# Graph attention on eight cores: the row of rho is read from SBUF instead of PSUM by the instructions that make DVE's weights

## The chip, the cores and the metric

One Trainium2 chip (trn2), all 8 cores; each core computes 1024 of the 8192 output rows from its own slice of the adjacency and the whole of x, and no core talks to another. The metric is device microseconds of the slowest core. The engines of a core are named as in the profile: PE (TensorE), DVE (VectorE), ACT (ScalarE), POOL (GpSimd) and SP (SyncE, which here only issues transfers).

## The reference

```
h = x @ W                                   # 8192 x 128
e[i,j] = leaky_relu(h[i]@a_src + h[j]@a_dst, 0.2)
valid = (adj > 0) & (h.sum(1) != 0)
att = softmax over valid j of e             # 0 where not valid
L = number of valid j in row i
attention = att * L where att >= 1e-4, else 0   # rows whose top is not over 1e-4: 0
out = layernorm(x + elu(h + attention @ h))
```

The kernel works with factors. With s the source term, d the target term of a node and K the largest d, the exponential of leaky_relu(s_i + d_j) is, up to a factor of the row and a factor D_j of the column, the larger of rho_i and b_j: rho is a number of the row, the smaller of 1 and exp(-0.8 (s_i + K)), and b_j is exp(0.8 (d_j - K)). So the unnormalised weight of an edge is q = max(rho_i, b_j) * mask, and D_j is multiplied into h_j (the tile hD). The threshold 1e-4 becomes a number tau_i of each row, with which q is compared.

## The kernel before, in words

The core's 1024 rows lie along the free axis in three chunks of 384, 384 and 256 (WIDTHS). The 8192 columns lie on the partitions, in 64 tiles of 128. A weight tile (c, j) is therefore 128 x 384 (or 256) in fp32, a piece of the large ring q_sb. Masks come from adjT in units of eight tiles, by DMAs that POOL issues (`load`, L435, L441); there are four slots, so unit n waits for the stats of unit n - 4. DVE turns a unit into 0 and 1 in place (`masks`, L677, L680).

For each chunk the work is: weights q; branches (ACT, L584, which of rho and b was the larger); row sums by small matmuls of mask and branch (PE `row_stats`, L1151, L1159); from them DVE's threshold tau (`threshold`, L808 to L828, on 128 x 2 or 128 x 3 elements); tau spread over all partitions by PE into PSUM (tau_ps); kept-weights, q times (q above its threshold); and the product of kept-weights with hD on PE (L1206), 64 tiles into acc_ps. Last come ELU (DVE, L864, L868) and layernorm.

Kept-weights are shared out by the pattern KEPT_TURNS: DVE makes one in a single operation (`kept`, L783: tau from PSUM, q from SBUF); for a tile of POOL's, ACT first makes `above` (L623) and POOL multiplies (L492: both inputs in SBUF). In chunk 0 POOL has three of five tiles, in chunk 1 every other one, in chunk 2 sixteen in all. POOL also multiplies h by D (`scale_h`, L483) in 16 steps, 12 of them in the first stage, splits two columns into bf16 parts early on (L391, L395), and makes four weight tiles of chunk 0 itself (POOLED, L501 and L505).

The order on each engine is written out by hand. First all 64 tiles of chunk 0 go through weights, branches and stats. Then, while chunk c is thresholded and multiplied, tile by tile, the weights, branches and stats of chunk c + 1 run some eight tiles ahead of the product (`weights_until`, L362); on DVE a step is one weight of chunk c + 1 and then, if the tile is DVE's, one kept-weight of chunk c. Every engine works its queue in order.

The change touches rho. ACT computes the whole row, spread over all partitions, into SBUF: rho_row (L552 for the first 384 columns, L556 and L559 for the rest). For chunk 0, DVE clamps it to 1 and writes it into the PSUM bank rho_ps[0] (L725); for chunks 1 and 2 ACT copies the piece into the banks in turn (`rho_copy`, L568, L573; before the weights of chunk 1 begin, and once those of chunk 0 that read the other bank are through). DVE's weights (`weights`, L751, the operation at L772) read rho from PSUM and the mask from SBUF. POOL, which makes its four from rho_row, clamps on its own.

Of the kernel before, what the change touches and what calls it, by code (L numbers as in the profile page):

```python
# [7 lines left out]
WIDTHS = (384, 384, 256)  # L8
# [5 lines left out]
def factored_attention(nc, flag, xT, x_own, adjT, W, a, out):  # L14
# [13 lines left out]
    ALU = mybir.AluOpType  # L28
# [5 lines left out]
    NT = N // P  # L34
# [3 lines left out]
    W0 = WIDTHS[0]  # L38
    ROW0 = [sum(WIDTHS[:c]) for c in range(NC)]
# [28 lines left out]
    POOLED = (20, 31, 42, 52)  # L68
    POOL_LEAD = 5
    SCALED_FIRST = 12  # L70
    RHO_AT = 10
    SPREAD_AT = 8

    REST_AT = {"negatives": (16, 18), "elu": (44, 48), "moments": (46, 50), "normalised": (56, 60)}
# [16 lines left out]
    with ctx:  # L91
# [3 lines left out]
        def sem(name):  # L95
            return nc.alloc_semaphore(name)
# [20 lines left out]
        b_col = sb("b_col", [P, NT])  # L117
# [88 lines left out]
        rho0_ready = sem("rho0_ready")  # L206
        rho_link = sem("rho_link")
        rho_rows_ready = sem("rho_rows_ready")
        rho_copied = sem("rho_copied")
        x_col_link = sem("x_col_link")  # L210
        rho_col_ready = sem("rho_col_ready")
        mask_done = sem("mask_done")
# [220 lines left out]
        @block.gpsimd  # L433
        def _(pool):
            def load(n):  # L435

                if n >= NM:

                    pool.wait_ge(stat_done, unit_end(n - NM))
                c = chunk_of(n)  # L440
                pool.dma_start(mask_unit(n), adjT[c][n - UNIT0[c]]).then_inc(adj_loaded[n % NM], 16)  # L441

            nc.gpsimd.memset(ones_col[:, :], 1.0).then_inc(ones_ready, 1)
            nc.gpsimd.memset(ident[:, :], 0.0).then_inc(consts_zeroed, 1)
            nc.gpsimd.memset(pick_d[:, :], 1.0).then_inc(consts_zeroed, 1)
            nc.gpsimd.memset(a3[:, 2:3], 1.0).then_inc(consts_ready, 1)
            nc.gpsimd.memset(eps_col[:, :], EPS).then_inc(consts_ready, 1)
            pool.wait_ge(consts_zeroed, 2)

            nc.gpsimd.affine_select(out=pick_d[:, :], in_=pick_d[:, :], compare_op=ALU.is_equal,  # L450
                                    fill=0.0, base=-1, pattern=[[0, P]], channel_multiplier=1)\
              .then_inc(consts_ready, 1)
            nc.gpsimd.affine_select(out=ident[:, :], in_=ident[:, :], compare_op=ALU.not_equal,
                                    fill=1.0, base=0, pattern=[[-1, P]], channel_multiplier=1)\
              .then_inc(consts_ready, 1)


            pool.wait_ge(x_loaded[NX - 2], 16)
            for n in range(NM):
                load(n)  # L460

            pool.wait_ge(b_ready, 1)
            nc.gpsimd.tensor_scalar(b_steep[:, :], b_col[:, :], -STEEP, None, ALU.mult)\
              .then_inc(steep_ready, 1)
            pool.wait_ge(D_valid, 1)

            nc.gpsimd.tensor_scalar(minus_D[:, :], D_col, -1.0, None, ALU.mult).then_inc(D_split, 1)
            three_parts(nc.gpsimd, pool, minus_D[:, :], 1, D_split)
            pool.wait_ge(E_ready, 1)
            nc.gpsimd.tensor_scalar(twice_E[:, :], E_col[:, :], 2.0, None, ALU.mult).then_inc(E_split, 1)  # L470
            three_parts(nc.gpsimd, pool, twice_E[:, :], 4, E_split)
            nc.gpsimd.tensor_copy(column(mask_parts, 0), valid[:, :]).then_inc(valid_copied, 1)

            pool.wait_ge(E_even_ready, 1)
            nc.gpsimd.tensor_scalar(E_steep[:, :], E_even[:, :], STEEPER, None, ALU.mult)\
              .then_inc(steep_ready, 1)

            def scale_h(g):

                tiles = slice(g * HB, (g + 1) * HB)  # L480
                pool.wait_ge(h_copied, g + 1)
                source = h_own if (g + 1) * HB <= NR else hD
                nc.gpsimd.tensor_tensor(hD[:, tiles, :], source[:, tiles, :],  # L483
                                        D_sb[:, tiles, :].broadcast_to([P, HB, F]), ALU.mult)\
                  .then_inc(h_scaled, 1)

            def kept(c, j):

                m = pools_before(c, j)
                place, _ = weights_of(c, j)  # L490
                pool.wait_ge(above_ready, m + 1)
                nc.gpsimd.tensor_tensor(place, place, above[:, m % NB, 0:WIDTHS[c]], ALU.mult)\  # L492
                  .then_inc(p_pool, 1)

            def weights(j):

                m = POOLED.index(j)
                place, _ = weights_of(0, j)
                if m == 0:
                    pool.wait_ge(rho_raw, 1)  # L500
                nc.gpsimd.tensor_scalar(place, rho_row[:, 0:W0], 1.0, b_col[:, j:j + 1], ALU.min,  # L501
                                        ALU.max).then_inc(at_least_b, 1)
                pool.wait_ge(at_least_b, m + 1)
                pool.wait_ge(mask_done, unit_of(0, j) + 1)
                nc.gpsimd.tensor_tensor(place, place, mask_of(0, j), ALU.mult).then_inc(q_pool, 1)  # L505

            loaded = NM

            for j in range(NT):
                if j + POOL_LEAD in POOLED:  # L510
                    weights(j + POOL_LEAD)
                if j % 3 == 2 and j // 3 < SCALED_FIRST:
                    scale_h(j // 3)
                if loaded < NU and j == unit_end(loaded - NM) + 1:
                    load(loaded)
                    loaded += 1
            for c in range(NC):
                for j in range(NT):
                    if loaded < NU and weights_until(c, j) >= unit_end(loaded - NM) + LOAD_AFTER:
                        load(loaded)  # L520
                        loaded += 1
                    if c == 0 and j % 4 == 0 and SCALED_FIRST + j // 4 < NH:
                        scale_h(SCALED_FIRST + j // 4)
                    if is_pools(c, j):
                        kept(c, j)

        @block.scalar
        def _(act):
# [36 lines left out]
            nc.scalar.activation(rho_inv[:, :], x_col[:, 1, :], ACT.Exp, scale=1 - ALPHA)\  # L565
              .then_inc(rho_col_ready, 1)

            def rho_copy(c):  # L568
                act.wait_ge(rho_rows_ready, 1)
                if c >= 2:  # L570

                    act.wait_ge(q_done, (c - 1) * NT - len(POOLED))
                nc.scalar.copy(rho_ps[c % 2][:, 0:WIDTHS[c]],  # L573
                               rho_row[:, ROW0[c]:ROW0[c] + WIDTHS[c]]).then_inc(rho_copied, 1)

            def branches(c, j):

                n = branches_before(c, j)
# [48 lines left out]
            for j in range(NT):  # L627
                if j % 3 == 1 and j // 3 < NH:
                    h_copy(j // 3)
                if not is_direct(0, j):  # L630
                    branches(0, j)
                if j == DIRECT_COPY_AT:
                    act.wait_ge(direct_done, 1)
                    nc.scalar.copy(direct_row[:, :], k_ps[0:1, 0:WIDTHS[0]]).then_inc(direct_copied, 1)
                if j == RHO_AT:
                    rho_copy(1)
            made, shown = NT, 0
            for c in range(NC):
                for j in range(NT):
                    for g in range(made, weights_until(c, j - 1)):  # L640
                        branches(g // NT, g % NT)
                        if g == NT + TAU_AFTER + 1:
                            tau_copy(0)
                        if g == NT + RHO_AT:
                            rho_copy(2)
                    made = weights_until(c, j - 1)
                    if c + 1 < NC and j == TAU_AT[c] + 2:
                        tau_copy(c + 1)
                    if c and j == OUT_AT:
                        out_copy(c - 1)  # L650
                    due = min(NC * NT, c * NT + j + 1 + OVER_LEAD)
                    for g in range(shown, due):
                        if is_pools(g // NT, g % NT):
                            over(g // NT, g % NT)
                    shown = due
# [20 lines left out]
        def _(dve):  # L676
# [7 lines left out]
            for b in range(NH):  # L684
                if b == NH - 3:
# [36 lines left out]
            nc.vector.tensor_tensor(E_col[:, :], D_col, b_col[:, :], ALU.mult).then_inc(E_ready, 1)  # L722

            dve.wait_ge(rho_raw, 1)
            nc.vector.tensor_scalar(rho_ps[0][:, 0:W0], rho_row[:, 0:W0], 1.0, None,  # L725
                                    ALU.min).then_inc(rho0_ready, 1)


# [22 lines left out]
            def weights(c, j):  # L751
# [5 lines left out]
                if j == 0:  # L757
                    if c == 0:
                        dve.wait_ge(rho0_ready, 1)
                    else:  # L760
                        dve.wait_ge(rho_copied, c)
                place, first = weights_of(c, j)
                last = first + WIDTHS[c] // GW - 1
                if NG - NGX <= last < NG:
# [2 lines left out]
                if last >= NG:  # L767
# [2 lines left out]
                    c_old = max(k for k in range(NC) if GRAN0[k] <= old)  # L770
                    dve.wait_ge(mm_done, c_old * NT + (old - GRAN0[c_old]) * GW // WIDTHS[c_old] + 1)
                nc.vector.scalar_tensor_tensor(  # L772
                    out=place, in0=rho_ps[c % 2][:, 0:WIDTHS[c]], scalar=b_col[:, j:j + 1],
                    in1=mask_of(c, j), op0=ALU.max, op1=ALU.mult).then_inc(q_done, 1)

            def kept(c, j):
# [576 lines left out]
```

## Time and profile before

| what | us |
|---|---|
| median of three runs | 241.26 |
| the runs | 241.2, 241.26, 241.84 |
| span of the profiled execution, slowest core (core 3) | 240.9 |
| spans of the eight cores | 235.8 to 240.9 |

The time of a run is that of its slowest core on the device. The span is that of the profiled execution from the first instruction to the last on one core; the profiled execution has no time of its own beside it, so the span is set against the median of the runs, 0.36 us above it. Busy time of an engine is the union of its instructions. An instruction that waits for a semaphore doesn't count as busy; one that has been issued and is held inside the engine does, and looks longer.

### The profile page before, as it was taken

Reading aid. Unit: us, or ns where it says so; the run is one execution under the profiler, and the core shown is the slowest. Engines: PE = TensorE matmul, PEld = TensorE weight load, DVE = VectorE, ACT = ScalarE, POOL = GpSimd, SP = SyncE. Lnnn points to the kernel's source line nnn. Section 1 sums busy time; section 2 is a strip of 40 time slices with the busy share of each in tenths; the row PEclk is TensorE's granted clock in tenths of the full one; section 3 lists DMA queues with packets and bytes.
Section 4 is the critical chain, followed back from the end, with each engine's and each line's share of the span. In section 5 each row is a group of like instructions: output and inputs, shape, how many; then the busy total and the mean of one; then the engine's idle time right before and its main releaser. Section 6 shows DMA issues by size and latency. Waiting matters only on the chain.

```text
span 240.9 us, 4709 instructions; the slowest of 8 cores (235.8 to 240.9 us)
## 1 busy us (share of the span) xinstructions
PE 209.2 (87%) x1672; PEld 135.7 (56%) x1672; DVE 198.7 (82%) x453; ACT 159.7 (66%) x326; POOL 123.3 (51%) x160
## 2 busy tenths in 40 slices
PE   8799877899998259999999979999999889999900
PEld 7123377796545135565665645665665447888800
DVE  0254499999975999999999999999999777999560
ACT  2234359999656489899999959988999425810020
POOL 1003048788531219977878845866766725900000
PEclk9999958979999558999999999999999979999975
DMA  4987998469969991666565414645500002000100
GB/s 99 295 295 112 145 151 137 77 112 146 138 103 162 156 165 14 122 131 115 97 126 103 65 27 87 95 82 87 90 2 3 0 0 87 0 4 0 65 7 27
DMA packets 5646, 22.46 MB, mean 93 GB/s; under 512 B 880, under 2 KB 1392, under 8 KB 5616
## 3 DMA queue, kind: packets, MB, share of 16 engines
q0 software_dynamic: 3456, 16.78, 43.3%
q1 hardware_dynamic: 2160, 5.31, 7.2%
q8 instruction: 15, 0.25, 0.4%
q14 instruction: 15, 0.12, 0.2%
HBM read 38.34 MB, written 0.52 MB: 161 GB/s over the span
## 4 chain that ended last, share of the span: by engine, by line
PE 42%; DVE 23%; DMA 14%; issue 8%; ACT 5%; POOL 4%; SPq 2%; DVEq 0%; ACTq 0%
PE acc_ps L1206 30%; DVE q_sb L772 10%; DMA mask<-in_adjT 8%; DMA q_sb<-in_xT 5%; PE acc_ps L1088 3%; DVE q_sb L783 3%; POOL q_sb L492 3%; DVE mask L680 3%; PE stat_ps L1151 3%; ACT branch L584 3%; PE stat_ps L1159 2%; PE tau_ps L1166 2%; PE o_ps L1088 1%; SPq L405 1%; DVE tau_sb L808 1%
## 5 line engine op out<-in xcount | busy, mean ns | idle before, releaser
L1206 PE MATMUL acc_ps<-q_sb,hD 128*128 128x384 f32 (+1 forms) x384 | 123.6, 469 | 3.5 <-DVE q_sb L783 2.0
L584 ACT ACTIVATE branch<-q_sb,b_steep 128x384 bf16<-128x384 f32 (+1 forms) x178 | 94.4, 571 | 17.4 <-DVE q_sb L772 17.4
L492 POOL TENSOR_TENSOR q_sb<-q_sb,above 128x384 f32<-128x384 f32 (+1 forms) x86 | 77.0, 908 | 39.2 <-ACT above L623 38.1
L772 DVE SCALAR_TENSOR_TENSOR q_sb<-rho_ps,b_col,mask 128x384 f32<-128x384 f32 (+1 forms) x188 | 96.3, 558 | 0.2
L1206 PEld LDWEIGHTS acc_ps<-q_sb,hD 128*128 128x128 f32 x384 | 70.2, 193 | 37.8 <-POOL q_sb L492 10.4
L623 ACT ACTIVATE above<-tau_row,E_steep 128x384 bf16<-128x384 f32 (+1 forms) x86 | 49.0, 582 | 1.0 <-POOL q_sb L492 0.2
L1151 PEld LDWEIGHTS stat_ps<-mask_parts,mask 128*128 128x128 bf16 x512 | 29.0, 97 | 31.6 <-ACT branch L584 17.0
L1151 PE MATMUL stat_ps<-mask_parts,mask 128*128 128x7 bf16 (+1 forms) x512 | 31.8, 168 | 12.1 <-ACT branch L584 10.2
L783 DVE SCALAR_TENSOR_TENSOR q_sb<-tau_ps,E_even,q_sb 128x256 f32<-128x256 f32 (+1 forms) x74 | 35.2, 516 | 1.4 <-ACT tau_row L592 1.4
L441 POOL DMA_DIRECT2D mask<-in_adjT x24 | 17.2, 717 | 32.8 <-DMA q_sb<-in_xT 16.7
L680 DVE TENSOR_SCALAR mask<-mask 128x3072 bf16<-128x3072 bf16 (+1 forms) x24 | 23.7, 989 | 7.4 <-DMA mask<-in_adjT 7.3
L1159 PE MATMUL stat_ps<-branch_parts,branch 128*128 128x6 bf16 x470 | 28.9, 166 | 0.0
L688 DVE TENSOR_REDUCE row_tops<-q_sb 3x1 f32<-3x512 f32 x16 | 10.6, 672 | 17.1 <-ACT q_sb L544 17.1
L1159 PEld LDWEIGHTS stat_ps<-branch_parts,branch 128*128 128x128 bf16 x470 | 23.5, 96 | 0.0
L783 DVE SCALAR_TENSOR_TENSOR q_sb<-rho_ps,E_even,q_sb 128x384 f32<-128x384 f32 x32 | 19.0, 604 | 0.0
L483 POOL TENSOR_TENSOR hD<-hD,D_sb 128x512 f32<-128x512 f32 x14 | 14.5, 1041 | 1.8 <-ACT hD L538 1.7
L1088 PE MATMUL acc_ps<-W_sb,q_sb 128*128 128x128 f32 x88 | 14.8, 324 | 0.0
L1088 PEld LDWEIGHTS acc_ps<-W_sb,q_sb 128*128 128x128 f32 x88 | 13.1, 229 | 1.4 <-issue 1.3
L1111 PE MATMUL acc_ps<-q_sb,Wa 128*3 128x512 f32 x22 | 12.5, 662 | 1.3 <-DMA q_sb<-in_xT 1.3
L544 ACT COPY q_sb<-acc_ps 3x512 f32<-3x512 f32 x11 | 6.3, 575 | 11.0 <-PE acc_ps L1111 11.0
L1102 PEld LDWEIGHTS stat_ps<-ident,q_sb 3*128 3x128 f32 x64 | 5.0, 135 | 12.2 <-ACT q_sb L544 12.2
L1166 PE MATMUL tau_ps<-q_sb,D_sb 128*1 128x384 f32 x28 | 11.3, 484 | 0.0
(123 smaller groups left out, 123.1 us busy)
## 6 DMA issues: line engine op xcount, KB each, us to landing
mask<-in_adjT POOLq DMA_DIRECT2D x16, 768.0 KB, 9.8
q_sb<-in_xT SPq DMA_DIRECT2D x8, 512.0 KB, 11.2
mask<-in_adjT POOLq DMA_DIRECT2D x8, 512.0 KB, 5.8
q_sb<-in_x_own SPq DMA_DIRECT2D x1, 512.0 KB, 3.3
out_dram<-q_sb SPq DMA_DIRECT2D x2, 192.0 KB, 1.9
out_dram<-q_sb SPq DMA_DIRECT2D x1, 128.0 KB, 2.7
W_sb<-in_W SPq DMA_DIRECT2D x1, 64.0 KB, 1.9
a<-in_a SPq DMA_DIRECT2D x2, 0.5 KB, 2.0
```

What stands on the lines that cost most here:

```text
L441: pool.dma_start(mask_unit(n), adjT[c][n - UNIT0[c]]).then_inc(adj_loaded[n % NM], 16)
L492: nc.gpsimd.tensor_tensor(place, place, above[:, m % NB, 0:WIDTHS[c]], ALU.mult)\
L584: nc.scalar.activation(branch[:, n % NV, 0:WIDTHS[c]], weights_of(c, j)[0], ACT.Sigmoid, bias=b_steep[:, j:j + 1], scale=STEEP).then_inc(b ...
L623: nc.scalar.activation(above[:, m % NB, 0:WIDTHS[c]], tau_row[:, c % 2, 0:WIDTHS[c]], ACT.Sigmoid, bias=E_steep[:, j:j + 1], scale=-STEEPER)\
L680: nc.vector.tensor_scalar(mask_unit(n), mask_unit(n), 0.0, None, ALU.is_gt)\
L772: nc.vector.scalar_tensor_tensor(out=place, in0=rho_ps[c % 2][:, 0:WIDTHS[c]], scalar=b_col[:, j:j + 1], in1=mask_of(c, j), op0=ALU.max, o ...
L783: nc.vector.scalar_tensor_tensor(out=place, in0=tau_ps[c % 2][:, 0:WIDTHS[c]], scalar=E_even[:, j:j + 1], in1=place, op0=ALU.is_le, op1=AL ...
L1088: last = nc.tensor.matmul(h_ps[g % NHB][:, t * F:(t + 1) * F], xT_sb[:, j * P:(j + 1) * P], W_sb[:, :], start=True, stop=True)
L1151: last = nc.tensor.matmul(stat[:, SK * i:SK * i + (1 if direct else 7)], m[:, i * P:(i + 1) * P], mask_parts[:, j, 0:1 if direct else 7], ...
L1159: last = nc.tensor.matmul(stat[:, SK * i + 1:SK * i + 7], branch[:, at, i * P:(i + 1) * P], branch_parts[:, j, :], start=False, stop=(j == ...
L1166: last_direct = nc.tensor.matmul(k_ps[0:1, 0:WIDTHS[0]], D_sb[:, j, :], weights_of(c, j)[0], start=(j == DIRECT[0]), stop=(j == DIRECT[-1]))
L1206: nc.tensor.matmul(acc_ps[c % 2][:, 0:WIDTHS[c]], hD[:, j, :], weights_of(c, j)[0], start=(j == 0), stop=(j == NT - 1)).then_inc(mm_done, 1)
```

## The change

All weights that DVE makes read rho_row in SBUF. The clamp of chunk 0 is written back into rho_row in place. ACT's two copies into PSUM, their semaphore and the wait before the second are gone; the weights of chunks 1 and 2 wait for ACT's last step on rho_row instead. POOL's own weights wait for the clamp and drop their min with 1.

```diff
-    RHO_AT = 10
...
-                    pool.wait_ge(rho_raw, 1)
-                nc.gpsimd.tensor_scalar(place, rho_row[:, 0:W0], 1.0, b_col[:, j:j + 1], ALU.min,
-                                        ALU.max).then_inc(at_least_b, 1)
+                    pool.wait_ge(rho0_ready, 1)
+                nc.gpsimd.tensor_scalar(place, rho_row[:, 0:W0], b_col[:, j:j + 1], None, ALU.max)\
+                  .then_inc(at_least_b, 1)
...
-            def rho_copy(c):
-                act.wait_ge(rho_rows_ready, 1)
-                if c >= 2:
-
-                    act.wait_ge(q_done, (c - 1) * NT - len(POOLED))
-                nc.scalar.copy(rho_ps[c % 2][:, 0:WIDTHS[c]],
-                               rho_row[:, ROW0[c]:ROW0[c] + WIDTHS[c]]).then_inc(rho_copied, 1)
-
...
-                if j == RHO_AT:
-                    rho_copy(1)
...
-                        if g == NT + RHO_AT:
-                            rho_copy(2)
...
-            nc.vector.tensor_scalar(rho_ps[0][:, 0:W0], rho_row[:, 0:W0], 1.0, None,
+            nc.vector.tensor_scalar(rho_row[:, 0:W0], rho_row[:, 0:W0], 1.0, None,
                                     ALU.min).then_inc(rho0_ready, 1)
...
-                        dve.wait_ge(rho_copied, c)
+                        dve.wait_ge(rho_rows_ready, 1)
...
                 nc.vector.scalar_tensor_tensor(
-                    out=place, in0=rho_ps[c % 2][:, 0:WIDTHS[c]], scalar=b_col[:, j:j + 1],
+                    out=place, in0=rho_row[:, ROW0[c]:ROW0[c] + WIDTHS[c]], scalar=b_col[:, j:j + 1],
                     in1=mask_of(c, j), op0=ALU.max, op1=ALU.mult).then_inc(q_done, 1)
```

## Rows read from the trace of the kernel before

**Rows 1.** The page: the span; busy time of each engine, share of the span, instructions.

```profile
span 240.9 us, 4709 instructions; the slowest of 8 cores (235.8 to 240.9 us)
...
PE 209.2 (87%) x1672; PEld 135.7 (56%) x1672; DVE 198.7 (82%) x453; ACT 159.7 (66%) x326; POOL 123.3 (51%) x160
```

**Rows 2.** Windows A, B, C and the rest: length, busy us (instructions) by engine, clock, DMA.

```profile
34.33:78.74 44.41, 40.35 (x492) 29.79 (x491) 39.73 (x70) 36.34 (x71) 28.03 (x39) 0.92 0.82 127
87.88:138.30 50.42, 48.90 (x448) 29.68 (x449) 50.21 (x92) 48.34 (x96) 42.14 (x45) 0.96 0.56 100
138.30:187.70 49.40, 47.49 (x379) 28.88 (x376) 48.52 (x118) 42.52 (x96) 31.55 (x36) 1.00 0.34 58
187.70:240.90 53.20, 39.61 (x182) 30.87 (x180) 37.33 (x118) 15.08 (x34) 15.16 (x22) 0.89 0.07 22
```

**Rows 3.** Waits of DVE in A: engine line, waited for, us in total, times, longest.

```profile
DVE mask L680 <- DMA mask<-in_adjT: 4.6, 3, 2.7
```

**Rows 4.** The chain that ended last, in order of time: start us, us, what.

```profile
44.61 0.37 ACT rho_ps L573
...
67.91 9.93 DMA mask<-in_adjT
...
89.00 4.33 PE acc_ps L1206 x8
...
97.33 2.69 PE acc_ps L1206 x8
```

**Rows 5.** Groups of DVE's instructions by form: names, shapes, count; busy us, mean ns; idle before.

```profile
L772 DVE SCALAR_TENSOR_TENSOR q_sb<-rho_ps,b_col,mask 128x384 f32<-128x384 f32 x124 | 68.5, 603 | 0.2
...
L783 DVE SCALAR_TENSOR_TENSOR q_sb<-tau_ps,E_even,q_sb 128x384 f32<-128x384 f32 x26 | 15.6, 602 | 0.0
...
L868 DVE SCALAR_TENSOR_TENSOR h_own<-h_own,q_sb 128x384 f32<-128x384 f32 x2 | 1.1, 558 | 0.1
...
L725 DVE TENSOR_SCALAR rho_ps<-rho_row 128x384 f32<-128x384 f32 x1 | 0.6, 561 | 0.0
```

**Rows 6.** Windows A, B, C with L772, DVE's weights, alone: length, busy us (count).

```profile
34.33:78.74 44.41, 31.24 (x58) 0.92 0.82 127
87.88:138.30 50.42, 32.63 (x59) 0.96 0.56 100
138.30:187.70 49.40, 26.99 (x62) 1.00 0.34 58
```

**Rows 7.** Timeline of DVE at 189 us: start us, us, engine, line, operation.

```profile
190.04 0.83 DVE L811 TENSOR_TENSOR tau_sb<-tau_sb,sums 128x2 f32<-128x2 f32 x1
190.91 0.83 DVE L813 TENSOR_TENSOR tau_sb<-tau_sb,rho_inv 128x2 f32<-128x2 f32 x1
191.67 0.15 DVE L814 TENSOR_SCALAR tau_sb<-tau_sb 128x2 f32<-128x2 f32 x1
...
191.99 0.16 DVE L818 TENSOR_TENSOR tau_sb<-tau_sb 128x2 f32<-128x2 f32 x1
```

**Rows 8.** Timeline of POOL at 189 us.

```profile
188.20 3.53 POOL L492 TENSOR_TENSOR q_sb<-q_sb,above 128x384 f32<-128x384 f32 x4
```

**Rows 9.** Timeline of DVE at 128 us.

```profile
128.06 0.94 DVE L680 TENSOR_SCALAR mask<-mask 128x3072 bf16<-128x3072 bf16 x1
```

**Rows 10.** Timeline of POOL at 128 us.

```profile
128.18 3.49 POOL L492 TENSOR_TENSOR q_sb<-q_sb,above 128x384 f32<-128x384 f32 x3
```

**Rows 11.** Windows A, B, C with L441, POOL's issues of mask loads, alone.

```profile
34.33:78.74 44.41, 4.63 (x7) 0.92 0.82 127
87.88:138.30 50.42, 6.07 (x7) 0.96 0.56 100
138.30:187.70 49.40, 3.59 (x5) 1.00 0.34 58
```

**Rows 12.** Windows B and C with L783, the kept-weights of DVE, alone.

```profile
87.88:138.30 50.42, 14.44 (x24) 0.96 0.56 100
138.30:187.70 49.40, 18.02 (x30) 1.00 0.34 58
```

More of the change, by code:

```diff
@@ L208, in factored_attention @@
         rho_rows_ready = sem("rho_rows_ready")
-        rho_copied = sem("rho_copied")
         x_col_link = sem("x_col_link")
```

## The prediction

> **What bounds the kernel now.** I read the page's head first, then the engines' busy time by stage, then single operations. The head shows PE busiest and DVE close behind, with POOL at half the span [rows 1]. That is an average over unlike stages, so the second view cuts the span at four places [rows 2]. Stage A (34.33 to 78.74 us) makes the weights of chunk 0; stage B (87.88 to 138.30) multiplies chunk 0 while chunk 1's weights are made; stage C (138.30 to 187.70) does the same one chunk later; after it no more weights are made. In B, DVE is busy 50.21 of 50.42 us and PE 48.90; in C, DVE 48.52 of 49.40 and PE 47.49. So B and C are bound by DVE, with PE 1.5 and 1.9 us behind it: DVE that slows is paid in full, DVE that speeds up meets PE almost at once. A is mixed: DVE is busy 39.73 of 44.41 us, and all its idle time, 4.6 us, is a wait for mask loads [rows 2, 3]. On the chain that load, issued at 67.91, takes 9.93 us [rows 4]; POOL issues it once the stats of tile 39 are done, so it hangs on DVE's weights of that tile, some 7 us upstream.
>
> **The change, part by part.** *The operand.* Of the 192 weight tiles POOL makes four; each of DVE's 188 is one instruction with rho in PSUM and the mask in SBUF, and the change gives it two SBUF tensors. Alone that should be cheaper: a weight of 384 columns takes 603 ns, and the same operation with both tensors in SBUF, the ELU's last step, 558 ns [rows 5]. I take 45 ns for every weight, the 256-wide ones too. There are 58 in A, 59 in B, 62 in C [rows 6] and 9 between A and B.
>
> *What it sets free.* The clamp at L725 writes SBUF instead of PSUM. Its 561 ns [rows 5] bound the gain; I take 0.1 us. ACT's two copies of rho go. Of the first 0.37 us is on the chain, at 44.61 us [rows 4]; I take 0.4, and nothing for the other, since ACT has time left in a longer B. The waits that move cost nothing: row 0's release stays the clamp, the other rows are ready before stage A's first ten weights are done, and POOL's first own weight starts only later, behind its scaling of h. POOL's weight loses one of two scalar operations in an instruction; nothing is taken.
>
> *What two SBUF tensors cost beside POOL.* This is the large term. At 189 us DVE runs its threshold, instructions on 128x2 elements, while POOL runs its products back to back: four in 3.53 us, 0.88 each [rows 7, 8]. The DVE instructions with two SBUF tensors, L811 and L813, take 0.83 us each. The next one, L814, reads one tensor and takes 0.15 us, and L818, with two tensors and POOL now idle, takes 0.16. L811 starts at 190.04, just behind a POOL product's start at 189.96, and ends at 190.87, when that product ends. So a DVE instruction with two SBUF tensors waits for POOL's whole instruction, less about its own 0.16 us. The lock holds the other way too: DVE's mask comparison at 128.06 runs 0.94 us, and POOL's three products from 128.18 take 3.49 us instead of 2.65 [rows 9, 10]. The kept-weights of DVE, with one tensor in PSUM, aren't held: 26 of them beside POOL still average 602 ns [rows 5].
>
> No row shows a *scalar_tensor_tensor* with two SBUF tensors beside a reading POOL: the two ELU steps ran when POOL was through. The Trainium skill, SBUF — State Buffer, "Who interferes with whom", speaks against the change here: any DVE instruction with two SBUF inputs contends with a GpSimd instruction that reads SBUF, the later one waiting for all of the first. By that the new weights are held as L811 is; without it the sum below is bounded by nothing at one end and by this price at the other. I take the price of the L811 row, as the nearest in kind: same engine, same partner, two SBUF tensors.
>
> So weights and POOL's reading instructions run one after the other. DVE's own kept-weights can still run beside POOL; mask comparisons could not before either. POOL's DMA issues work on no SBUF tensor of their own as input, so I leave them out of its time [rows 2, 11].
> - A: DVE 39.73 less 58 x 0.045 is 37.1; POOL 28.03 less 4.63 of DMA issue is 23.4, in 39 less 7, 32 instructions. In sequence 60.5 us; the last 0.16 us of each POOL instruction is given back, 5.1, so 55.4, against 44.41: **+11.0**. Ends: +16.1 with nothing given back, +4 if about half of POOL's time fell into DVE's waits or between its weights.
> - B: DVE 50.21 less 2.7 is 47.5; POOL 42.14 less 6.07 is 36.1 in 38 instructions. In sequence 83.6. Given back: 0.16 x 38, 6.1, and of the 24 kept-weights, 14.44 us [rows 12], the half. POOL asks mid-weight, gets its turn when that weight ends, and of five weights two are followed by a kept-weight, which hides 0.6 us of POOL; hence about half. 83.6 - 6.1 - 7.2 = 70.3 against 50.42: **+19.9**. Ends +33.2 (nothing hidden) and +12.7 (all kept-weights hidden).
> - C: DVE 48.52 less 2.8 is 45.7; POOL 31.55 less 3.59 is 28.0 in 31 instructions. In sequence 73.7; less 5.0, less half of 18.02 [rows 12], 59.7 against 49.40: **+10.3**. Ends +24.3 and +1.3.
> - Afterwards DVE makes no weights, and that stretch keeps its length.
>
> 11.0 + 19.9 + 10.3 - 0.5 = +40.7 us. The profiled span is 240.9, the median of three runs 241.26; the 0.36 us around the span is kept. 240.9 + 40.7 + 0.4 = **282 us**. The ends of the three stages alone give 18 and 73.6 us, so 259 to 315.
>
> What is late next: DVE's weights release ACT's branches, these PE's stats, and PE's stats the next mask load on POOL, queued behind POOL's products, which now wait for DVE in turn. PE becomes the waiting engine in B and C, idle by some 20 and 12 us.
>
> **The rivals.** *No exclusion for this instruction* (the other side). If the weights, with a bf16 mask as the second tensor, don't take the port that POOL reads by, only the 45 ns stay. The place is B and C: DVE gains 2.7 and 2.8 us there, PE lets 1.5 and 1.9 through; 9 x 0.045 is 0.4 between the stages, and 0.5 from the copies: -4.3, so 237 us. It decides wherever a weight beside a POOL product keeps under 0.6 us. For it: no row shows this instruction held. Against it: two different instructions were held, and their like ran in 0.16 us as soon as POOL was idle [rows 7]. The Trainium skill, VectorE: DVE Perf Modes, "Rules for kernel authors", would have an operand that many operations read copied out of PSUM first; by that rule the time would come out here. Chance 5%.
>
> *Held for part only.* The port might change hands inside an instruction that is long on both sides; the held rows are of two columns, which wait to their end in either case. At half the price, +20, so 261 us. Against it: the mask comparison, 0.94 us long, cost POOL 0.84 us, nearly all of it [rows 9, 10]. 10%.
>
> *PE's clock falls as well.* PE would wait a quarter of B and C. The first eight products after the idle stretch before 89 us took 4.33 us, at the lower of the two levels, against 2.69 later [rows 4]: 0.2 us more for each record. If all of B and C, about 112 records each, ran at the lower level, that is 23 us a stage; B's 21 us of PE idle nearly hides it, C's 12 us doesn't: about +13, so 295 us. Against it: a PE that is late is busy throughout, and in B and C, where PE already falls idle now and then, the granted clock is 0.96 and 1.00 [rows 2]. 8%.
>
> *The change doesn't do what it says:* the diff leaves no weight on PSUM, so no chance is put there.
>
> **How the numbers follow.** The sum as worked out has 77%, the three rivals 5, 10 and 8. The range goes from 260 to 312: it takes in the half-price and clock cases and nearly all between the ends, and leaves out the rival on the other side and the extreme in which nothing is hidden. A measurement of this kernel tells 0.3%, about 0.7 us, from no change. Faster by more: 0.04; within: 0.01; slower: 0.95, all cases but the first rival.
>
> **What would show it.** In the profile of the changed kernel the weights' line should average about 0.8 to 1.1 us instead of 0.6, with DVE still busy throughout B and C, and single weights ending with POOL's products; POOL's products should average over 1.1 us; kept-weights should stay at 0.60. Weights before POOL's first and after its last product, or in gaps of POOL, should take about 0.56. B should last about 70 us, C 60, A 55, and the end from PE's last chunk on stay as it is. PE's clock should stay high. Weights at 0.56 beside POOL's products would refute the main step; held weights with a stage no longer would show that another engine hid it; a mean PE clock under 0.8 in B or C would bring in the third rival.

## The result, and the profile after

The changed kernel takes 287.67 us (median of four runs, 287.27 to 289.34) against 241.23 for the kernel before: 1.1938 times as long, 95% interval 1.1875 to 1.2001, or 46 us. The forecast was 282, with a range of 260 to 312. Line numbers below are those of the changed kernel: L758 are DVE's weights, L769 its kept-weights, L666 the mask comparisons, L490 POOL's products. In some executions of a kernel the cores of one die show a lower granted clock than the others and take longer; no such execution is set against the rest here, so the second one of "One stage undone", first kernel (270.26 us), is left out below.

The head of the page of the changed kernel:

```profile
span 286.0 us, 4706 instructions; the slowest of 8 cores (283.5 to 286.0 us)
...
PE 228.3 (80%) x1672; PEld 140.2 (49%) x1672; DVE 249.0 (87%) x453; ACT 165.6 (58%) x324; POOL 135.7 (47%) x160
```

Against [rows 1], DVE is busy 50 us longer, PE only 19 and POOL 12; the span has grown by 45. The stages, cut at the same events as in [rows 2] (first weight; first weight behind the mask load of chunk 1; first kept-weight; last kept-weight of chunk 0; last one ahead of the row sums of chunk 2), with the columns of [rows 2]:

```profile
34.42:88.22 53.80, 42.07 (x473) 30.54 (x472) 52.95 (x71) 36.78 (x69) 37.66 (x40) 0.85 0.67 105
97.56:169.25 71.69, 59.57 (x464) 33.08 (x464) 71.66 (x94) 52.24 (x96) 46.56 (x46) 0.89 0.41 69
169.25:233.30 64.05, 53.09 (x381) 28.64 (x379) 63.74 (x118) 43.97 (x96) 30.64 (x35) 0.97 0.24 42
233.30:286.00 52.70, 38.52 (x164) 30.18 (x160) 37.77 (x118) 14.64 (x33) 14.65 (x21) 0.88 0.07 22
```

A grew from 44.41 to 53.80 us, B from 50.42 to 71.69, C from 49.40 to 64.05; the rest shrank from 53.20 to 52.70, and the gap between A and B grew by 0.2. So the whole loss lies in the three stages in which weights are made. In B and C DVE is idle for 0.03 and 0.31 us; PE is busy for 59.57 and 53.09 us of them.

DVE's groups by form:

```profile
L758 DVE SCALAR_TENSOR_TENSOR q_sb<-rho_row,b_col,mask 128x384 f32<-128x384 f32 x124 | 100.8, 863 | 0.0
L758 DVE SCALAR_TENSOR_TENSOR q_sb<-rho_row,b_col,mask 128x256 f32<-128x256 f32 x64 | 41.0, 676 | 0.0
...
L769 DVE SCALAR_TENSOR_TENSOR q_sb<-tau_ps,E_even,q_sb 128x384 f32<-128x384 f32 x26 | 15.7, 605 | 0.0
...
L711 DVE TENSOR_SCALAR rho_row<-rho_row 128x384 f32<-128x384 f32 x1 | 0.4, 353 | 0.0
```

The weights went from 603 to 863 ns, the kept-weights, which keep an operand in PSUM, from 602 to 605. Before the change no weight on any of the eight cores took longer than 0.62 us, with POOL at work beside them; now single ones of the slowest core take up to 3.26 us in A, 1.39 in B and 1.44 in C. Windows of the weights alone in A, B and C; under them those of the mask comparisons alone in B and C, first after the change and then before it:

```profile
34.42:88.22 53.80, 44.80 (x58) 0.85 0.67 105
97.56:169.25 71.69, 51.96 (x59) 0.89 0.41 69
169.25:233.30 64.05, 39.49 (x62) 0.97 0.24 42
```

```profile
97.56:169.25 71.69, 9.54 (x7) 0.89 0.41 69
169.25:233.30 64.05, 8.59 (x7) 0.97 0.24 42
```

```profile
87.88:138.30 50.42, 7.51 (x7) 0.96 0.56 100
138.30:187.70 49.40, 5.67 (x7) 1.00 0.34 58
```

Weights are busy 13.6 us longer in A, 19.3 in B and 12.5 in C [rows 6]; mask comparisons 2.0 and 2.9 us longer in B and C. In B the two together are the whole +21.3 us. The same at single instructions, DVE's timeline near 130 us and then POOL's:

```profile
128.39 1.13 DVE L758 SCALAR_TENSOR_TENSOR q_sb<-rho_row,b_col,mask 128x384 f32<-128x384 f32 x2
...
129.97 2.97 DVE L758 SCALAR_TENSOR_TENSOR q_sb<-rho_row,b_col,mask 128x384 f32<-128x384 f32 x3
132.87 0.60 DVE L769 SCALAR_TENSOR_TENSOR q_sb<-tau_ps,E_even,q_sb 128x384 f32<-128x384 f32 x1
133.40 1.45 DVE L758 SCALAR_TENSOR_TENSOR q_sb<-rho_row,b_col,mask 128x384 f32<-128x384 f32 x2
```

```profile
130.22 2.31 POOL L490 TENSOR_TENSOR q_sb<-q_sb,above 128x384 f32<-128x384 f32 x2 [2.70 <-ACT above L613]
132.99 0.91 POOL L490 TENSOR_TENSOR q_sb<-q_sb,above 128x384 f32<-128x384 f32 x1 [0.46 <-ACT above L613]
133.84 0.59 POOL L439 DMA_DIRECT2D mask<-in_adjT  x1
```

While POOL is idle two weights take 1.13 us. POOL starts a product at 130.22, inside the first of the next three, and its two products take 2.31 us where two unhindered ones took 1.76 [rows 8]; the three weights take 2.97 us. At 132.99 POOL takes its turn beside the kept-weight of 132.87, which is not held, and the two weights behind it lose 0.3 us. This is the alternation that the prediction described. Unheld weights show too, eight in a row with POOL reading nothing, in DVE's timeline near 83 us. The second line is from the kernel before, with rho in PSUM:

```profile
83.12 4.31 DVE L758 SCALAR_TENSOR_TENSOR q_sb<-rho_row,b_col,mask 128x384 f32<-128x384 f32 x8
...
70.88 4.28 DVE L772 SCALAR_TENSOR_TENSOR q_sb<-rho_ps,b_col,mask 128x384 f32<-128x384 f32 x8
```

4.31 us for eight: 0.53 apart, 0.60 long. That is no shorter than with rho in PSUM, 4.28 us for eight and 603 ns for one [rows 5].

### The profile page after: what moved, and what is told of

It is laid out like the page before. It is cut to its first block, busy times and chain, and to the rows that moved or that the text cites. A ratio compares the mean times of both kernels' runs of the same rounds, so it can differ in the third digit from the quotient of the medians.

```text
span 286.0 us, 4706 instructions; the slowest of 8 cores (283.5 to 286.0 us)
## 1 busy us (share of the span) xinstructions
PE 228.3 (80%) x1672; PEld 140.2 (49%) x1672; DVE 249.0 (87%) x453; ACT 165.6 (58%) x324; POOL 135.7 (47%) x160
## 4 chain that ended last, share of the span: by engine, by line
DVE 39%; PE 37%; issue 9%; POOL 6%; ACT 4%; DMA 2%; SPq 0%; DVEq 0%; ACTq 0%
PE acc_ps L1192 26%; DVE q_sb L758 25%; DVE mask L666 5%; DVE q_sb L769 4%; PE acc_ps L1097 4%; POOL q_sb L490 3%; DMA q_sb<-in_xT 2%; PE o_ps L1097 2%; ACT branch L574 2%; ACT above L613 2%; PE stat_ps L1088 2%; PE stat_ps L1137 1%; POOL mask_parts L389 1%; PE stat_ps L1145 1%; POOL rest L393 1%
## 5 line engine op out<-in xcount | busy, mean ns | idle before, releaser
L1192 PE MATMUL acc_ps<-q_sb,hD 128*128 128x384 f32 (+1 forms) x384 | 136.2, 495 | 14.2 <-DVE q_sb L769 10.8
L758 DVE SCALAR_TENSOR_TENSOR q_sb<-rho_row,b_col,mask 128x384 f32<-128x384 f32 (+1 forms) x188 | 141.7, 800 | 0.0
L574 ACT ACTIVATE branch<-q_sb,b_steep 128x384 bf16<-128x384 f32 (+1 forms) x178 | 97.9, 573 | 60.3 <-DVE q_sb L758 57.7
L490 POOL TENSOR_TENSOR q_sb<-q_sb,above 128x384 f32<-128x384 f32 (+1 forms) x86 | 81.0, 953 | 71.5 <-ACT above L613 71.3
L1192 PEld LDWEIGHTS acc_ps<-q_sb,hD 128*128 128x128 f32 x384 | 71.5, 201 | 59.5 <-DVE q_sb L769 23.6
L1137 PE MATMUL stat_ps<-mask_parts,mask 128*128 128x7 bf16 (+1 forms) x512 | 34.2, 169 | 27.9 <-ACT branch L574 21.0
L769 DVE SCALAR_TENSOR_TENSOR q_sb<-tau_ps,E_even,q_sb 128x256 f32<-128x256 f32 (+1 forms) x74 | 35.3, 518 | 1.6 <-ACT tau_row L582 1.6
L1145 PE MATMUL stat_ps<-branch_parts,branch 128*128 128x6 bf16 x470 | 30.5, 166 | 0.0
L439 POOL DMA_DIRECT2D mask<-in_adjT x24 | 14.8, 616 | 31.6 <-DMA q_sb<-in_xT 16.6
L666 DVE TENSOR_SCALAR mask<-mask 128x3072 bf16<-128x3072 bf16 (+1 forms) x24 | 28.5, 1189 | 0.0
L481 POOL TENSOR_TENSOR hD<-hD,D_sb 128x512 f32<-128x512 f32 x14 | 18.6, 1340 | 2.7 <-ACT hD L536 2.7
L769 DVE SCALAR_TENSOR_TENSOR q_sb<-rho_ps,E_even,q_sb 128x384 f32<-128x384 f32 x32 | 19.1, 606 | 0.0
L1074 PEld LDWEIGHTS acc_ps<-W_sb,q_sb 128*128 128x128 f32 x88 | 13.6, 238 | 1.3 <-issue 1.3
## 6 DMA issues: line engine op xcount, KB each, us to landing
q_sb<-in_xT SPq DMA_DIRECT2D x8, 512.0 KB, 10.7
```

Source lines behind the costliest of these rows:

```text
L574: nc.scalar.activation(branch[:, n % NV, 0:WIDTHS[c]], weights_of(c, j)[0], ACT.Sigmoid, bias=b_steep[:, j:j + 1], scale=STEEP).then_inc(b ...
L666: nc.vector.tensor_scalar(mask_unit(n), mask_unit(n), 0.0, None, ALU.is_gt)\
L758: nc.vector.scalar_tensor_tensor(out=place, in0=rho_row[:, ROW0[c]:ROW0[c] + WIDTHS[c]], scalar=b_col[:, j:j + 1], in1=mask_of(c, j), op0= ...
L769: nc.vector.scalar_tensor_tensor(out=place, in0=tau_ps[c % 2][:, 0:WIDTHS[c]], scalar=E_even[:, j:j + 1], in1=place, op0=ALU.is_le, op1=AL ...
L1074: last = nc.tensor.matmul(h_ps[g % NHB][:, t * F:(t + 1) * F], xT_sb[:, j * P:(j + 1) * P], W_sb[:, :], start=True, stop=True)
L1137: last = nc.tensor.matmul(stat[:, SK * i:SK * i + (1 if direct else 7)], m[:, i * P:(i + 1) * P], mask_parts[:, j, 0:1 if direct else 7], ...
```

## The experiments

**Theory:** a weight whose two tensors lie in SBUF waits for a POOL instruction that reads SBUF, and the reverse. **Rivals:** rho in SBUF is slow by itself or beside any SBUF traffic; the lower clock of PE costs part of it; the stages are bound together, so that the cost can't be told apart by place. The kernel before was run again beside the experiments, on the same chip each time: beside the first four it took 241.2 us, beside the next four 241.45 and beside the last two, in a single run, 242.98.

### POOL writes, but doesn't read

```diff
-                nc.gpsimd.tensor_tensor(place, place, above[:, m % NB, 0:WIDTHS[c]], ALU.mult)\
-                  .then_inc(p_pool, 1)
+                nc.gpsimd.memset(place.bitcast(bf16), 0.5).then_inc(p_pool, 1)
```

> The changed kernel, but POOL's kept-weights are not multiplied: POOL fills the tile with a constant (a write without any read, over twice as many half-size elements so that it lasts somewhat like the product). Left out: the threshold of POOL's tiles. Theory (a weight with two SBUF tensors waits for a POOL instruction that reads SBUF): in stages B and C the weights go back to 0.60 and 0.47 us beside POOL, B to about 50 us and C to about 50, stage A stays at 53.8, where POOL's reads of h are untouched; the time falls from 287.7 to about 252 us. Rival (rho in SBUF is slow beside any work on SBUF, POOL's writes and PE's reads included): weights stay at 0.8 us and more, B and C keep at least half of their +21 and +15 us, the time stays over 265 us.

Measured: 251.28 us, ratio 1.0396 (1.0278 to 1.0514). Stages A, B, C, and DVE's and POOL's timelines near 122 us:

```profile
34.23:87.96 53.73, 43.06 (x473) 31.40 (x472) 52.88 (x71) 36.79 (x69) 37.71 (x40) 0.82 0.66 114
97.30:149.06 51.76, 49.82 (x461) 30.77 (x462) 51.56 (x93) 48.65 (x95) 36.23 (x45) 0.95 0.52 93
149.06:198.47 49.41, 48.36 (x383) 29.32 (x383) 48.50 (x118) 43.03 (x97) 25.72 (x36) 1.00 0.34 55
```

```profile
121.58 1.66 DVE L757 SCALAR_TENSOR_TENSOR q_sb<-rho_row,b_col,mask 128x384 f32<-128x384 f32 x3
...
123.70 1.13 DVE L757 SCALAR_TENSOR_TENSOR q_sb<-rho_row,b_col,mask 128x384 f32<-128x384 f32 x2
```

```profile
121.81 0.74 POOL L490 MEMSET q_sb<- 128x768 bf16 x1 [1.25 <-ACT above L612]
122.82 0.74 POOL L490 MEMSET q_sb<- 128x768 bf16 x1 [0.27 <-ACT above L612]
124.34 0.74 POOL L490 MEMSET q_sb<- 128x768 bf16 x1 [0.78 <-ACT above L612]
```

A keeps its 53.7 us, B is back at 51.8 and C at 49.4. POOL's writes of 0.74 us run beside weights that take 1.66 us for three, unheld. The write is 0.2 us shorter than the product, but the weights beside it show no part of a wait: from 111 us on, when POOL has made its last step on h, not one on any of the eight cores takes longer than 0.62 us. Ahead of that a few still do, up to 1.39 us: the weights of B are busy 34.27 us instead of 32.63, about as much as B's remaining 1.3 us over 50.42. The rival of any SBUF traffic falls: it takes a reading POOL instruction.

### No products on POOL, rho in PSUM and in SBUF

Both kernels, before and changed, with DVE making every kept-weight:

```diff
-    KEPT_TURNS = ("DPPDP", "DP", 8 * "DPDPD" + 24 * "D")
+    KEPT_TURNS = ("D", "D", "D")
```

> The kernel before, with all kept-weights made by DVE and none by POOL, so POOL reads SBUF only in stage A and for four steps on h afterwards. Both theories: DVE has 35 kept-weights of 0.53 us more in B and 31 in C, so the time rises from 241.2 by 34 to 42 us, to about 279 us. It is the base for the next kernel.

> The changed kernel, with all kept-weights made by DVE and none by POOL. Theory (weights wait for POOL's reads): without POOL's products the operand's place costs nothing in B and C; only stage A's +9 us stays, with 3 us for POOL's last three steps on h, so 9 to 13 us above the one with rho in PSUM. Rival (the operand in SBUF is slow by itself): 40 us or more above it, as in the kernels with POOL's products.

Measured: 275.03 us with rho in PSUM, less than the 279 expected; 287.65 with rho in SBUF, 12.6 more, where 9 to 13 were expected. Stages A, B, C of the one in PSUM, then of the one in SBUF:

```profile
33.47:78.01 44.54, 40.19 (x492) 29.57 (x491) 39.41 (x71) 36.19 (x71) 28.71 (x39) 0.92 0.84 127
88.14:157.56 69.42, 58.96 (x464) 28.70 (x464) 69.39 (x127) 36.38 (x61) 6.39 (x10) 0.94 0.42 73
157.56:220.68 63.12, 56.49 (x381) 27.52 (x381) 62.81 (x150) 31.87 (x65) 2.11 (x4) 0.97 0.26 43
```

```profile
35.60:89.32 53.72, 45.72 (x481) 34.07 (x479) 52.87 (x72) 37.40 (x70) 37.71 (x40) 0.79 0.67 112
99.64:169.28 69.64, 58.23 (x464) 27.75 (x464) 69.61 (x127) 36.12 (x60) 6.39 (x10) 0.97 0.40 69
169.28:232.65 63.37, 56.59 (x381) 27.30 (x381) 63.06 (x149) 31.99 (x65) 2.11 (x4) 0.97 0.25 42
```

B is 69.4 and 69.6 us, C 63.1 and 63.4: without POOL's reads the place of the operand makes no difference. A, where POOL still scales h, keeps its cost, 53.72 against 44.54, 9.2 us; the 2.1 us by which A starts later on the one core, at 35.60 instead of 33.47, are no cost of the operand, as the start of A lies between 31.5 and 35.6 us on the cores of the second kernel and between 32.3 and 34.3 on those of the first. And the second kernel is as fast as the changed one (287.67): with rho in SBUF, handing 86 of the 192 kept-weights to POOL gains nothing that shows, while in PSUM it was worth 275.03 - 241.2, some 34 us.

### PE kept busier

```diff
+                if c < 2:
+                    if c == 0 and j == 0:
+                        pe.wait_ge(rho_raw, 1)
+                    ones = ones_col[:, :].broadcast_to([P, P])
+                    nc.tensor.matmul(rho_ps[0][:, 0:P], ones, ones, start=True, stop=True)
```

> The changed kernel, with one extra 128x128 matmul after each product of chunks 0 and 1 into a bank that nobody reads, so that PE is busier and its clock should be granted in full in stage B (it was 0.89 there). Theory (DVE is never idle in B and C, so PE's clock costs nothing): the time stays within 1 us of the changed kernel's. Rival (the lower clock costs part of the +46 us): the clock in B goes to 0.96 or more and the time falls by 3 to 10 us.

Measured: 287.81 us (287.37 to 287.96), ratio 1.1904 (1.1803 to 1.2005). Stages B and C:

```profile
97.68:169.33 71.65, 64.32 (x575) 46.44 (x576) 71.61 (x92) 52.34 (x96) 46.41 (x46) 0.97 0.40 70
169.33:234.03 64.70, 62.16 (x502) 44.88 (x501) 63.87 (x120) 44.70 (x97) 31.11 (x36) 1.00 0.24 42
```

The granted clock rises from 0.89 to 0.97 in B and from 0.97 to 1.00 in C; B lasts 71.65 us instead of 71.69, C 64.70 instead of 64.05. On the other cores it rises too, from between 0.87 and 0.93 in B to between 0.94 and 1.00. The clock did fall in the changed kernel, and in B and C it cost nothing that shows: a PE that waits for DVE has the time. A, where the clock fell from 0.92 to 0.85, has no filler; there DVE has 0.85 us of idle time, none of it a wait for PE.

### One stage undone

Rho of chunk 1 alone back in PSUM, copied there by ACT as before the change:

```diff
-                    out=place, in0=rho_row[:, ROW0[c]:ROW0[c] + WIDTHS[c]], scalar=b_col[:, j:j + 1],
+                    out=place, in0=(rho_ps[1][:, 0:WIDTHS[1]] if c == 1 else
+                                    rho_row[:, ROW0[c]:ROW0[c] + WIDTHS[c]]),
+                    scalar=b_col[:, j:j + 1],
```

> The changed kernel, with rho of chunk 1 alone copied into PSUM by ACT again and read there; chunks 0 and 2 stay in SBUF. Chunk 1's weights are made in stage B. Theory (the cost is made where weights and POOL's reads meet, stage by stage): B goes back from 71.7 to about 51 us, A stays at 53.8 and C at 64 us; the time is about 267 us. Rival (a stage that is freed only passes the wait on to the next, or the stages are bound together): C grows by over 5 us, or B stays over 60 us.

Measured: 267.76 us, one run. Stages A, B, C:

```profile
34.51:88.60 54.09, 43.84 (x473) 32.23 (x472) 53.24 (x72) 37.15 (x70) 37.01 (x40) 0.79 0.63 111
97.92:149.10 51.18, 50.00 (x462) 30.67 (x463) 50.36 (x92) 48.98 (x96) 42.47 (x46) 0.95 0.56 94
149.10:213.36 64.26, 52.79 (x383) 28.41 (x382) 63.80 (x120) 44.19 (x96) 30.77 (x36) 1.00 0.24 42
```

Rho of chunk 0 alone back in PSUM; the clamp writes there again, and POOL's own weights clamp by themselves:

```diff
-                    out=place, in0=rho_row[:, ROW0[c]:ROW0[c] + WIDTHS[c]], scalar=b_col[:, j:j + 1],
+                    out=place, in0=(rho_ps[0] if c == 0 else rho_row)[:, ROW0[c]:ROW0[c] + WIDTHS[c]],
+                    scalar=b_col[:, j:j + 1],
```

> The changed kernel, with rho of chunk 0 alone clamped into PSUM again and read there, and POOL's own weights clamping by themselves as before; chunks 1 and 2 stay in SBUF. Theory: stage A goes back from 53.8 to about 44.5 us, B and C stay at 71.7 and 64; the time is about 278 us. Rival (stage A waits for mask loads in any case, and the loads take what is gained): A stays over 50 us, the time over 284 us.

Measured: 276.45 us (275.7 to 277.22), ratio 1.146 (1.1382 to 1.1538). Stages A, B, C:

```profile
33.84:78.17 44.33, 39.06 (x484) 28.71 (x482) 39.60 (x70) 35.71 (x69) 28.86 (x39) 0.91 0.88 125
87.34:158.99 71.65, 59.14 (x463) 32.26 (x464) 71.62 (x92) 52.26 (x96) 46.48 (x46) 0.91 0.41 73
158.99:223.29 64.30, 52.24 (x381) 28.09 (x380) 63.84 (x119) 44.27 (x96) 30.77 (x36) 1.00 0.24 42
```

Each undone stage goes back to its length before the change, 51.2 and 44.3 us, and the other two keep theirs to 0.3 us. The stages don't hide or pass on each other's cost; 19.9 us return with chunk 1 and 11.2 with chunk 0, and what is left, 46.4 - 31.1 = 15.3, is close to C's +14.65. Chunk 2 alone was not put back.

### The scalar of a weight

```diff
-                    out=place, in0=rho_ps[c % 2][:, 0:WIDTHS[c]], scalar=b_col[:, j:j + 1],
+                    out=place, in0=rho_ps[c % 2][:, 0:WIDTHS[c]], scalar=0.5,
```

and the same in the changed kernel, on rho_row.

> The kernel before, with the number 0.5 in the place of the per-partition scalar b in DVE's weights. Left out: b in these weights. It measures where the 45 ns between a weight (603 ns, tensor in PSUM, scalar per partition) and the ELU step (558 ns, both in SBUF, a number as scalar) come from. If from the scalar: 384-wide weights at about 558 ns here and, unheld, in the next kernel. If from PSUM: 603 here, and the next kernel at 558. If from the bf16 mask: 603 in both.

> The changed kernel, with the number 0.5 in the place of b in DVE's weights, which leaves b out of them. Unheld weights, those between POOL's instructions, of 384 columns: about 558 ns if the scalar per partition or PSUM costs the 45 ns (the kernel before this one tells which), 603 if neither does. The held ones wait for POOL as in the changed kernel, so the time stays between 278 and 288 us.

Measured: 238.24 and 282.12 us, one run each. DVE's weights of 384 columns in the first, by form; then DVE's timeline on a core of the second, eight unheld weights:

```profile
L772 DVE SCALAR_TENSOR_TENSOR q_sb<-rho_ps,mask 128x384 f32<-128x384 f32 x124 | 61.2, 543 | 1.1 <-PE acc_ps L1206 1.0
```

```profile
78.25 3.83 DVE L758 SCALAR_TENSOR_TENSOR q_sb<-rho_row,mask 128x384 f32<-128x384 f32 x8
```

543 ns with a number and rho in PSUM, 603 with a scalar per partition. In SBUF eight weights with a number take 3.83 us, 0.47 apart, against 4.31 and 0.53 with the scalar above. So the scalar per partition costs 60 ns, and moving this operand from PSUM to SBUF nothing that can be seen. The ELU step from which the prediction took its 45 ns has a number as scalar.

### POOL's own weights

On the slowest core of the changed kernel the first instruction of each of POOL's four weights took 1.25 to 2.59 us, on that of the kernel before 0.58. The kernel with two scalar steps again, and one with a single step but with DVE's chunk 0 in PSUM:

```diff
-                nc.gpsimd.tensor_scalar(place, rho_row[:, 0:W0], b_col[:, j:j + 1], None, ALU.max)\
-                  .then_inc(at_least_b, 1)
+                nc.gpsimd.tensor_scalar(place, rho_row[:, 0:W0], 1.0, b_col[:, j:j + 1], ALU.min,
+                                        ALU.max).then_inc(at_least_b, 1)
```

> The changed kernel, with POOL's four own weights again in two scalar steps, min with 1 and max with b. In the changed kernel their first instruction took 1.25 to 2.59 us against 0.58 before. Theory (it waits while DVE's weights follow one another without a gap): 1.2 to 2.7 us here too, the time within 1 us of the changed kernel's. Rival (the form with one step is slow by itself): back to about 0.6 us, or 0.6 plus one weight.

> Rho of chunk 0 in PSUM for DVE, chunks 1 and 2 in SBUF, and POOL's four own weights in one scalar step from the row in SBUF, which isn't clamped to 1 here: that clamp is left out for these four tiles. Theory: with nothing of DVE's holding it but mask comparisons, POOL's one-step instruction takes 0.5 to 0.6 us. Rival (the form is slow by itself): 1.2 us or more in all four.

Measured: 287.89 and 277.68 us. POOL's instruction, shortest, median and longest of four in ns, with two steps beside weights in SBUF and then with one step beside weights in PSUM:

```profile
L499 POOL TENSOR_SCALAR q_sb<-rho_row,b_col x4: 572/1130/1928, 50.3 to 76.3; 128x384 f32<-128x384 f32 x4
```

```profile
L499 POOL TENSOR_SCALAR q_sb<-rho_row,b_col x4: 1246/1603/2038, 46.6 to 67.3; 128x384 f32<-128x384 f32 x4
```

Here my theory fell in its main point. With one step no instance is under 1.2 us even where DVE's weights don't hold it, so the form with one step is about 0.67 us slower by itself; with two steps the shortest is 0.57 us, and only what lies above that is put down to waiting for DVE. The kernel with rho of chunk 0 alone back in PSUM differs from the second of these two in this step alone, and settles it: with two steps the shortest took 0.57 to 0.59 us on each of its eight cores, with one step 1.23 to 1.25. It cost the kernel nothing that shows: 287.89 us, in one run, with two steps against 287.67.

## Why the prediction was right, and where not

**What bounds it, and the main mechanism: right.** Two SBUF tensors make DVE's weights and POOL's reading instructions exclude one another, which had been read from 128x2 instructions at 189 us [rows 7, 8]; the kernel in which POOL writes without reading, and the pair without products, show it from both sides. The Trainium skill's rule (SBUF — State Buffer, "Who interferes with whom"), which had to carry the step from those small instructions to the weights, agrees with the runs in both its halves: a reading POOL instruction holds the weight (863 ns on average, single ones up to 3.26 us), one that only writes doesn't (at most 0.62 us).

One reading behind it was wrong. The prediction set L814, which reads one tensor and takes 0.15 us, against L811 and L813. But POOL's products end at 191.73 (188.20 + 3.53 [rows 8]), and L814 starts at 191.67 [rows 7]: POOL was through. In the changed kernel an instruction with one tensor is held. DVE's line and then POOL's:

```profile
236.07 0.84 DVE L802 TENSOR_SCALAR tau_sb<-tau_sb 128x2 f32<-128x2 f32 x1
```

```profile
232.31 4.58 POOL L490 TENSOR_TENSOR q_sb<-q_sb,above 128x384 f32<-128x384 f32 x5 [0.35 <-ACT above L613]
```

It ends with the last product, at 236.9; all eight cores show 0.84 us for it, and the one of the kernel before, with POOL through, 0.17. The mask comparisons, held too, also read one tensor. So two SBUF tensors are not the only way to be held; what makes a `tensor_scalar` one of them was not tested here.

**The 45 ns per weight: wrong.** The step "I take 45 ns for every weight" compared two instructions that differ in more than the place of a tensor. No saving shows; 60 ns lie in the scalar per partition. In the sum it stood for 2.6, 2.7 and 2.8 us, 8 us in all, more than the 5.7 us by which the forecast was short. Without it the sum would have read 290, too much by 2.4: part of the closeness of 282 is luck, as errors of opposite sign met in it. The Trainium skill (VectorE: DVE Perf Modes, the section on the TRN2 errata) counts 62 cycles less for an SBUF source than for a PSUM source; this instruction shows no difference (603 ns from PSUM, 0.60 us from SBUF).

**The stages.** A: 55.4 us forecast, 53.80 measured; without the saving the sum would have been 58.0. It had let POOL's time fill DVE's whole wait for mask loads, and that wait did go: of the 4.6 us nothing is left, and the 0.85 us of idle time is a wait for a tile of POOL's. POOL's own term was too large: 23.4 - 5.1, 18.3 us, were to come onto DVE, whose busy time grew by 13.2. Part of the rest is the small POOL instructions (128x64) at the start of A, which the sum charged like long ones: the six weights from 34.42 us, beside them, took 3.44 us, the six before the change 3.24. Where the remainder ran is not shown. B: 70.3 and 71.69; without the saving the sum would have been 73.0, so slightly more of POOL's time was hidden than assumed. C: 59.7 and 64.05, the largest miss. Of its 4.3 us, 2.8 are the saving; the other 1.5 lie within a term that was costed at nothing, "mask comparisons could not before either": they take 2.9 us longer in C and 2.0 in B, though nothing in them changed. A comparison comes right behind a weight, the place where POOL takes its turn now; that this is why was not tested.

**What it sets free:** the clamp takes 353 ns instead of 561, 0.2 for the 0.1 taken. "POOL's weight loses one of two scalar operations; nothing is taken" was wrong in its sign (the form with one step takes 0.67 us more), without effect on the time that shows.

**The rivals.** No exclusion: refuted by the held weights. Held in part: at half the price the loss was to be 20 us and was 46; B came out 1.3 us under the sum without the saving, which has the full price, and C 1.5 above it. The clock: it fell, to 0.89 in B, as the rival said. PE was busy for 10.7 us more there and idle for 12 instead of the 20 forecast, and the filler shows that in B and C this cost nothing.

**The signs named ahead:** weights at 0.86 us, DVE without a pause, kept-weights at 0.60 and an unchanged end came true. POOL's products average 1.02 us, not over 1.1: most of the waiting fell on DVE's side, probably because POOL asks rarely, after ACT, and DVE all the time. Unheld weights at 0.56 did not come true, and PE's clock did not quite stay high (0.96 to 0.89 in B, 1.00 to 0.97 in C).

## What to carry to other kernels

Before an operand is moved from PSUM to SBUF, look at what POOL does in the same stage: here DVE's `scalar_tensor_tensor` with one tensor in PSUM ran beside POOL's reads, the same instruction with both in SBUF took turns with them, and that ate all that POOL's kept-weights contributed. Small instructions in a trace, whose length is known when nothing holds them, can show such an exclusion before the change is built; for each one that is taken to run free, see first that the other engine was at work. When a price is taken from another line of the profile, the two should differ in one thing alone; scalar operands count.

## What was not expected of the hardware

A POOL instruction can lose its turn for long. In the kernel with a number as scalar and rho in SBUF, on the slowest core, the first instruction of one of POOL's own weights lasted 11.43 us, while DVE's weights followed each other 0.47 us apart; it ended 1.1 us after the last of them. From 86.0 us on DVE stood for 7.5 us, waiting for the row sums of chunk 0, which need this tile. It happened once: the other 31 such instructions on the eight cores took at most 2.4 us. DVE can lose its turn more than once as well: in A of the changed kernel one weight, from 47.91 us, lasts 3.26 us while POOL runs two products of h and one of its own weights back to back from 48.14 to 51.41, and seven of the eight cores show such a weight. So the two engines do not strictly take turns. DVE's timeline in the kernel with a number, at the end of the weights, and then POOL's:

```profile
83.58 2.41 DVE L758 SCALAR_TENSOR_TENSOR q_sb<-rho_row,mask 128x384 f32<-128x384 f32 x5
93.49 0.17 DVE L776 TENSOR_REDUCE sums<-stat_ps 128x3 f32<-128x9 f32 x1 [7.49 <-PE stat_ps L1145]
```

```profile
75.68 11.43 POOL L499 TENSOR_SCALAR q_sb<-rho_row,b_col 128x384 f32<-128x384 f32 x1
```

A `tensor_scalar` on POOL with a single step (max) on 128x384 took 1.23 us and more in every instance, the one with two steps (min, then max) 0.57 us at its shortest; why is open.
